# Finish stage: POOL's addition to the next queries placed behind VectorE's sum; loops of finish and filter written out

**Profile.** One profiled execution on the slowest core, in us unless ns is written; L12 is line 12 of the kernel. 1 busy time (PEld: TensorE's weight loads), 2 busy tenths in 40 slices (PEclk: granted clock), 3 DMA queues, 4 the chain that ended last, 5 costly groups with the idle time before them and its releaser, 6 DMA issues. The chain is left out here.

```text
span 3129.1 us, 126704 instructions
## 1 busy us (share of the span) xinstructions
PE 2123.1 (68%) x49112; PEld 1492.2 (48%) x49112; DVE 2701.0 (86%) x10562; ACT 1351.4 (43%) x4849; POOL 1104.3 (35%) x1329
## 2 busy tenths in 40 slices
PE   1000000377777759999999999999999999566689
PEld 1000000244444446666666666666666666333379
DVE  6999999799999968888888888888888888699966
ACT  5100200155555535555555555555555555343455
POOL 0000000078888843333333333333333333244300
PEclk9999999999999955555555555555555555577789
DMA  4000000133333322222222222222222222322112
GB/s 170 0 0 0 0 0 0 56 126 133 137 136 131 137 74 48 48 47 47 47 48 45 47 47 48 48 47 47 48 46 48 45 47 48 91 96 97 68 72 100
DMA packets 379974, 197.12 MB, mean 63 GB/s; under 512 B 260016, under 2 KB 349368, under 8 KB 378296
## 3 DMA queue, kind: packets, MB, share of 16 engines
q1 hardware_dynamic: 378216, 189.41, 21.7%
q10 hardware_dynamic: 1232, 0.39, 0.1%
HBM read 98.14 MB, written 91.52 MB: 61 GB/s over the span
## 5 line engine op out<-in xcount | busy, mean ns | idle before, releaser
L1046 POOL TENSOR_TENSOR scan_lhs<-scan_raw_sb,scan_pair_mask 128x128 f32<-128x128 f32 x392 | 172.9, 462 | 939.7 <-ACT scan_raw_sb L1085 939.7
L1108 ACT ACTIVATE scan_sc_root<-scan_st 128x1 f32<-128x1 f32 x784 | 158.9, 203 | 691.2 <-DVE scan_st L1308 691.2
L1038 POOL TENSOR_SCALAR scan_kq_blocks<-scan_kq_compact,constants 128x256 f32<-128x256 f32 x392 | 359.2, 932 | 9.8 <-DMA scan_kq_compact<-dram_kq_features 9.4
L1161 PE MATMUL scan_zbar_ps<-scan_grad_sum,constants 32*32 32x128 f32 x1568 | 358.4, 406 | 0.0
L1188 PE MATMUL scan_w_ps<-scan_grad,scan_lhs_scaled 32*64 32x32 f32 x6264 | 341.8, 299 | 0.0
L764 PE MATMUL ps_qk<-constants,proj_w_nat 128*128 128x128 f32 x8 | 2.2, 434 | 499.5 <-DMA proj_b_row<-in_ttt_b_dram 499.5
L1182 PE MATMUL scan_z_ps<-scan_grad,scan_lhs_scaled 32*32 32x32 f32 x6264 | 258.1, 246 | 121.3 <-DVE scan_grad L1325 108.4
L460 DVE SCALAR_TENSOR_TENSOR pool<-pool,limits 128x12768 f32<-128x12768 f32 (+2 forms) x24 | 322.1, 13421 | 2.4 <-POOL pool L398 1.6
L1118 ACT ACTIVATE scan_lhs_scaled<-scan_lhs,scan_sc_rq 128x128 f32<-128x128 f32 x784 | 315.1, 402 | 8.2 <-DVE scan_sc_rq L1313 1.3
L1306 DVE CUSTOM_DVE_ANT_0 scan_sc_y<-scan_z_ps,scan_g_lr 128x32 f32<-128x32 f32 x784 | 150.0, 191 | 150.3 <-PE scan_z_ps L1182 133.2
L1177 PEld LDWEIGHTS scan_zbar_ps<-scan_w_state,scan_kq_blocks 64*32 64x32 f32 x6272 | 154.8, 136 | 237.7 <-issue 224.9
(11 more groups left out here) (294 smaller groups left out, 5792.6 us busy)
## 6 DMA issues: line engine op xcount, KB each, us to landing
dram_scan_rows<-proj_row SPq DMA_DIRECT2D x98, 272.0 KB, 2.1
scan_rows<-dram_scan_rows SPq DMA_DIRECT2D x784, 34.0 KB, 2.1
dram_kq_features<-proj_kqT SPq DMA_DIRECT2D x98, 256.0 KB, 2.1
scan_kq_compact<-dram_kq_features SPq DMA_DIRECT2D x196, 128.0 KB, 2.5
image<-in_x_dram SPq DMA_DIRECT2D x8, 1568.0 KB, 19.9
dram_q_tokens<-proj_qk_rotated SPq DMA_DIRECT2D x98, 128.0 KB, 1.7
dram_scan_outputs<-scan_zbar SPq DMA_DIRECT2D x784, 16.0 KB, 1.6
fin_z<-dram_scan_outputs SPq DMA_DIRECT2D x14, 896.0 KB, 5.0
```

The source lines that it names most:

```text
L1038: nc.gpsimd.tensor_scalar(kqE[:, p, :, :, j // 2, j % 2, :], kqc[:, j // 2, :, p * CH:(p + 1) * CH, :], k.chan_head[:, j % 2:j % 2 + 1], N ...
L1161: last = nc.tensor.matmul(zb_ps[half][rows_of(r), 0:HALF * HD], k.pair_ones[rows_of(r)], gsum[rows_of(r), at:at + HALF, :].rearrange("p n ...
```

**Timings so far.**

| what | before |
|---|---|
| median of 3 runs | 3131.47 us |
| the profiled execution's own time | 3130.91 us |
| its span in the profile | 3129.1 us |
| finish, from its first to its last sum z + q (start to start) | 2725.67 to 2957.80 us |
| busy in 2850 to 2900 us (finish): DVE, PE, POOL, ACT | 49.08, 30.89, 20.20, 18.81 us |
| DVE, start to start of two sums in a row | 17.86 us |
| the 14 sums z + q, shortest / median / longest | 2018 / 5502 / 5774 ns |
| busy in 3000 to 3050 us (filter): PE, DVE, ACT | 50.00, 35.13, 32.37 us |
| filter, start to start of the transposes of two strips | 4.65 us |
| granted TensorE clock, 2850 to 2900, then 3000 to 3050 us | 0.74, 1.00 |

**Reference program.**

```python
# third block, _ttt_linear: the scan's outputs per head and token
return ((W1n, b1n), xq + _ln(Z1_bar, g, bb, EPS_IN))       # g, bb: per head weight and bias
...
return _ln(out, post_w, post_b, EPS_IN) @ o_w.T            # norm over the 256 channels, projection
...
# fourth block: group norm, then a 4x4 filter on every channel, padding (2, 1)
x = x + _L2_conv_ref(_gn(x), ...)
x = x + _L3_conv_ref(_gn(x), L3_conv_kernel)
```

**Patch.** On POOL, the addition of the bias to the queries of step s now waits until VectorE has finished z + q of step s - 1. In both stages `skewed`, with its loop, is replaced by `in_step`, which writes out every turn with the same stages in the same order; the register computation and wait of `wait_apart`, needed in a loop only, become a plain wait.

```diff
+def in_step(stages, n):
+    for i in range(n + max(lag for lag, _ in stages)):
+        for lag, stage in stages:
+            if 0 <= i - lag < n:
+                stage(i - lag, (i - lag) % 2, (i - lag) // 2)
...
-def wait_apart(eng, done, sem, value):
-    if not isinstance(value, int):
-        eng.compute_val(value)
-        eng.wait_ge(done, 1)
-    eng.wait_ge(sem, value)
...
                 def heads(s, p, h):
                     pool.wait_ge(q_loaded[p], (h + 1) * 16)
+                    if later(s):
+                        pool.wait_ge(out_ready, s)
                     nc.gpsimd.tensor_tensor(q[:, p], q[:, p], b_row[:].rearrange("p (o c) -> p o c", o=1).broadcast_to([P, GT, C]),
                                             ALU.add).then_inc(qb_ready, 1)
                     pool.wait_ge(zr_ready, s + 1)
                     nc.gpsimd.tensor_tensor(z[:, p], z[:, p], ...
-                skewed(pool, [(1, heads)], STEPS)
+                in_step([(1, heads)], STEPS)
...
-                skewed(act, [(2, deviation), (1, head_deviation), (2, norm), (0, squares)], STEPS)
+                in_step([(2, deviation), (1, head_deviation), (2, norm), (0, squares)], STEPS)
...
-                    wait_apart(dve, b_read, stat_done, s + 1)
+                    dve.wait_ge(stat_done, s + 1)
...
-                    wait_apart(dve, b_read, y_read, (s + 1) * 4)
+                    dve.wait_ge(y_read, (s + 1) * 4)
...
-                skewed(dve, [(2, stats), (1, sums), (2, shifts), (1, heads), (4, block_stats), (3, add)], STEPS)
+                in_step([(2, stats), (1, sums), (2, shifts), (1, heads), (4, block_stats), (3, add)], STEPS)
...
-                skewed(pe, [(0, turn_over), (1, multiply)], CT * BLOCKS)
+                in_step([(0, turn_over), (1, multiply)], CT * BLOCKS)
```

More of the change, by code:

```diff
@@ L1387, in later @@
         def later(s, n=1):
-            return not isinstance(s, int) or s >= n
+            return s >= n
         with nc.Block() as block:
@@ L1404, in load @@
                     sp.dma_start(q[:, p], k.q_dram[bass.ds(s * GT, GT)].rearrange("t p c -> p t c")).then_inc(q_loaded[p], 16)
-                skewed(sp, [(0, load)], STEPS)
+                in_step([(0, load)], STEPS)
             @block.gpsimd
@@ L1495, in project @@
                             last.then_inc(y_done, 1)
-                skewed(pe, [(2, project)], STEPS)
+                in_step([(2, project)], STEPS)
             @block.vector
@@ L1611, in later @@
         def later(u, n):
-            return not isinstance(u, int) or u >= n
+            return u >= n
         with nc.Block() as block:
@@ L1623, in store @@
                     sp.dma_start(rows[t][:, bass.ds(s * STRIP, STRIP)], out[:, t, :]).then_inc(stored_x[t], 16)
-                skewed(sp, [(0, store)], CT * BLOCKS)
+                in_step([(0, store)], CT * BLOCKS)
                 for t in range(CT):
@@ L1643, in gather @@
                 def gather(u, t, s):
-                    last_strip = isinstance(s, int) and s == BLOCKS - 1
-                    lo = PAD0 if isinstance(s, int) and s == 0 else 0
+                    last_strip = s == BLOCKS - 1
+                    lo = PAD0 if s == 0 else 0
                     hi = SRC - 1 if last_strip else SRC
@@ L1665, in gather @@
                     move(BLOCKS - 1, 1, 0, SRC - 1).then_inc(src_ready, 1)
-                skewed(act, [(0, gather)], CT * BLOCKS, tail=2)
+                in_step([(0, gather)], CT * BLOCKS)
             @block.tensor
@@ L1729, in add @@
                         nc.vector.tensor_tensor(dst[:, :, b, :], img[:, :, b, :], filtered, ALU.add).then_inc(o_read, 1)
-                skewed(dve, [(0, pixels), (1, add)], CT * BLOCKS)
+                in_step([(0, pixels), (1, add)], CT * BLOCKS)
 INPUTS = {
```

**Outcome.** New time over old: 0.9856, so faster.

| what | before | after |
|---|---|---|
| median | 3130.38 us (3129.01 to 3134.38) | 3085.77 us (3085.58 to 3087.67) |
| the profiled execution's own time | 3130.91 us | 3085.58 us |
| its span in the profile | 3129.1 us | 3083.8 us |
| VectorE in finish, start to start of two sums | 17.86 us | 14.31 us |

The ratio of after to before is 0.9856, with a 95% interval of 0.9844 to 0.9867: 1.4% faster. (The median of before includes a run made beside the kernel after.)

A forecast was written before the change was run, and what follows sets the result against it. VectorE was taken to bound the finish stage and TensorE the filter; 3131.5 - 45.2 = 3086.3, less a little for the longer first sums, gave 3085.5 us, range 3078 to 3093.

The forecast's parts named there:

- 45.2 us from the sums: Finish stage, VectorE's chain: thirteen of fourteen sums of outputs and queries each lose 3.48 us, 13 x 3.48 = 45.2 us.
- waiting behind POOL's addition: Finish, VectorE's sum of outputs and queries: 3.48 of its 5.50 us is waiting; without an addition beside it, 2.02 us.
- the addition's new neighbours: Finish: held back, the addition lies beside per-tile statistics and about 1 us of the reduction; nothing charged.
- POOL did not become the limit: Finish: POOL's product keeps ending 0.31 us before the sum; POOL's 8 us fit into a step of 14.4 us.
- Writing out the loops: Finish and filter stages: almost no gain, 0 to -1 us; no gap at VectorE's loop turn, filter bound by TensorE.
- The danger that TensorE would stay at the lower clock in the filter: Filter: transposes 3.31 instead of 1.58 us; if half of 28 strips, 71 us come back, 3157 us; slower 0.03.

**Why the prediction was right.**

It said 3085.5 us, 46.0 us below the 3131.47 us of the kernel before, with 45.2 us from the sums; 3085.77 us was measured, 44.6 us below the later median of 3130.38 us.

**Main cause.** In the kernel before, VectorE's sum of outputs and queries stood still while POOL added the bias to the next step's queries. 13 of the 14 sums took 5.48 to 5.77 us where they need 2.02. With POOL's addition held back until the sum ended, all fourteen took 2.02 to 2.03 us, and the distance from the first sum to the last fell from 232.13 to 185.50 us, by 46.6 us. With this wait alone, and the loops kept, the kernel took 3086.77 us, 0.9858 of the kernel before (interval 0.9842 to 0.9875). With the loops written out and the wait left away it took 3132.05 us, 0.9995 of before (0.9986 to 1.0005).

**The sum's excess is waiting, not slower work.** The prediction read the 3.48 us that a sum took too long as waiting behind POOL's addition. That step held. What is left of VectorE's operation once POOL's is over is nearly the same whatever the overlap: 1.88 us after 1.70 us of overlap (VectorE's first scaling of z in the kernel before, 2718.02 to 2721.60, POOL until 2719.72), 1.90 us after 1.98 us (with only four of the seven tiles added beside the sum; a sum of 3.88 us and a kernel of 3112.77 us, 0.9937 of before), 1.88 us after 3.62 us (the steady step of before). If the two shared a rate, the rest would shrink with the overlap. The row of that first scaling:

```profile
2718.02 3.58 DVE L1518 TENSOR_TENSOR fin_z<-fin_z,fin_hr 128x1792 f32<-128x1792 f32 x1
```

The Trainium skill, in "SBUF — State Buffer", section "SBUF: two separate sides", describes the port pair of the two engines as an exclusive lock that the first to start holds for its whole instruction; the trace agrees, with POOL 0.35 us ahead and the sum 3.48 us late. The other order was seen once, where the addition was cut in two: VectorE's scaling began 0.03 us ahead and took its usual 2.02 us, and POOL's piece of three tiles took 3.65 us instead of 1.81.

**It depends on the kind of operation on VectorE.** The prediction charged nothing for the addition's new neighbours, from one reduction of 2.02 us seen beside an addition. That held: beside the addition now lie the statistics of the sum's result (0.41 us each, as before) and the start of the reduction (1.99 us, as with POOL idle). POOL's product of outputs and weights had always run beside statistics of the image and the additions of the projection, one of whose two tensors is in PSUM. Four of each took 2.20 and 2.44 us there, and as long in the last turns of the stage, where POOL was idle (2.20 and 2.44 us in the kernel before). When the addition was moved beside the scaling of z, a product of two SBUF operands, that product went from 2.02 to 5.44 us, the sum stayed at 2.01 us, and the kernel took 3134.58 us, 1.0004 of before. The Trainium skill, "SBUF — State Buffer", section "Who interferes with whom", has the same division: two SBUF inputs on VectorE contend with an operation of GpSimd that reads SBUF, one input outside the two-port modes does not. The runs here agree for what lay beside POOL: statistics, a reduction and additions with one tensor in PSUM kept their length, and products and sums of two SBUF tensors did not.

**POOL did not become the limit.** The prediction expected POOL's product to end as far ahead of the sum as before. It ended 0.32 us before the next sum, against 0.31 us, since both hang on the end of the scaling: 4.0 us of POOL against 4.5 us of VectorE work in between. The addition now ends 3.9 us before the product can begin.

**Writing out the loops gives almost nothing.** The prediction put this at 0 to -1 us, since it saw no gap at the loop's turn on VectorE. There is a small one: the step fell by 0.07 us more than the sum's 3.48, from 14.38 us with the loops to 14.31 us without. Most of it is the gap between statistics and aggregation, 0.10 us with the wait computed in a register and 0.04 us with a plain one. It stands in eight steps, 0.6 us in all. The filter's strips lie 4.65 us apart in both kernels, because TensorE has no gap there for a loop to leave.

**What the sum did not have.** The agreement of the totals within 0.3 us is partly luck: small terms cancelled, and the kernel before moved by 1.1 us between its two medians. Between the first and the last sum 46.6 us went: 46.0 in the sums themselves (45.2 at 3.48 each and 0.8 more for the three longer first ones) and 0.6 with the loops. At the end of the stage, for which the prediction had no term, 1.5 us came back: TensorE's last projection, which nothing hides, ran at a granted clock of 0.60 and 0.84 instead of 1.00 and 0.99, and its last 16 matmuls took 7.83 instead of 6.28 us. The same stretch was as long in all four kernels of the experiments, 22.1 to 22.4 us against 20.70 us, also in the two whose step was about as long as before, so it isn't tied to the shorter step; what sets it was not tested. The filter took 0.6 us less. The danger that TensorE would stay at the lower clock in the filter did not come true: from the third strip on its transposes take 1.58 us, as before.

**What to carry to other kernels.**

Where an operation of VectorE takes much longer in one place than another of the same shape, lay the timelines of VectorE and POOL side by side: if it ends a fixed time after POOL's operation, it was held up, and its excess is the whole price. Move POOL's work with a wait so that it lies beside VectorE operations with one SBUF input (statistics, reductions, sums with a PSUM operand), as long as POOL's own chain has the slack; here 4 us of work moved by about 2.5 us gave 1.4% of the kernel. Look at the first step too: nothing holds POOL's first addition back, and in both kernels VectorE's first scaling behind it took 3.58 us instead of 2.02. Such a wait can be added without touching the loops, and written-out loops are worth nothing where the bounding engine has no gap at the turn.

**Not expected of the hardware.**

The mean granted clock of TensorE over the whole span was 0.713 before and 0.632 after in the profiled executions, though after was faster. This is no effect of the change, as both values occur with either kernel: of 19 executions of the kernel before, 17 had 0.627 to 0.630 and two 0.712 (at 3134.38 and 3130.81 us, where the 17 took 3129.77 to 3139.28), and of four of the kernel after, three had 0.632 and one 0.719 (3085.61 us). In the two profiles the difference lies mostly where TensorE hardly works: in the first 500 us its clock was 1.00 before and 0.57 after, with 9.67 and 9.44 us busy. So the mean of a span said nothing of its time here; the clock has to be read in stretches where TensorE is the limit.

POOL's addition is not quite in proportion to its size: 3.97 us for seven tiles, 2.35 us (mean) for four and 1.81 us for three (thirteen of fourteen; the one beside VectorE's scaling took 3.65 us). Cutting it in two costs POOL about 0.2 us a step.
